# Second-layer features of network two: rounded in two parts, low halves on VectorE around the mask product

**Profiler page.** One profiled execution on the slowest core, in us unless ns is written; L12 is line 12 of the kernel. 1 busy time (PEld: TensorE's weight loads), 2 busy tenths in 40 slices (PEclk: granted clock), 3 DMA queues, 4 the chain that ended last, 5 costly groups with the idle time before them and its releaser, 6 DMA issues. The chain is left out here.

```text
span 1833.1 us, 37793 instructions
## 1 busy us (share of the span) xinstructions
PE 1760.7 (96%) x11840; PEld 1714.5 (94%) x11840; DVE 1460.2 (80%) x3843; ACT 1074.9 (59%) x2222; POOL 841.6 (46%) x1023
## 2 busy tenths in 40 slices
PE   7999999999999999999899999999999999999996
PEld 6999999999999999999799999999999999999996
DVE  6888888888888888888677777777777777777775
ACT  5565555565555565556556556656565665656664
POOL 4655566655566655566723332333333233322333
PEclk9999999999999999999899999999999999999998
DMA  5100111000111000112111101111011110111100
GB/s 177 34 22 29 40 40 37 24 30 29 40 40 37 24 31 29 40 40 76 54 33 41 39 10 31 40 40 40 9 40 31 40 40 13 35 31 40 40 18 18
DMA packets 55991, 68.79 MB, mean 38 GB/s; under 512 B 3616, under 2 KB 54304, under 8 KB 55968
## 3 DMA queue, kind: packets, MB, share of 16 engines
q1 hardware_dynamic: 55968, 68.51, 11.7%
HBM read 43.33 MB, written 25.17 MB: 37 GB/s over the span
## 5 line engine op out<-in xcount | busy, mean ns | idle before, releaser
L534 POOL TENSOR_TENSOR n_proj_lo<-n_proj,n_proj_hi 128x384 fp32r<-128x384 f32 x256 | 261.0, 1022 | 118.1 <-ACT n_proj_hi L451 117.4
L67 PE MATMUL n_ps_w<-n_w_hi,hT_halves 128*128 128x384 f32 x1152 | 271.8, 344 | 1.1 <-ACT n_ident_r L517 1.1
L72 PE MATMUL n_ps_w<-n_w_hi,hT_halves 128*128 128x384 f32 x1152 | 262.8, 335 | 0.0
L77 PE MATMUL n_ps_w<-n_w_lo,hT_halves 128*128 128x384 f32 x1152 | 262.7, 335 | 0.0
L451 ACT ACTIVATE n_proj_hi<-n_proj 128x384 fp32r<-128x384 f32 x256 | 132.9, 519 | 169.5 <-DVE n_proj L711 169.5
L1182 POOL TENSOR_TENSOR n_c_sigma<-n_c_var,n_half 128x2 f32<-128x2 f32 x64 | 44.6, 696 | 381.0 <-DVE n_c_var L1293 381.0
L72 PEld LDWEIGHTS n_ps_w<-n_w_hi,hT_halves 128*128 128x128 f32 x1152 | 206.2, 188 | 0.0
L77 PEld LDWEIGHTS n_ps_w<-n_w_lo,hT_halves 128*128 128x128 f32 x1152 | 206.0, 188 | 0.0
L67 PEld LDWEIGHTS n_ps_w<-n_w_hi,hT_halves 128*128 128x128 f32 x1152 | 194.8, 189 | 1.4 <-ACT n_ident_r L517 1.4
L711 DVE TENSOR_TENSOR n_proj<-n_ps_w,row 128x384 f32<-128x384 f32 x256 | 142.1, 555 | 48.6 <-PE n_ps_w L77 47.0
L1096 ACT ACTIVATE n_wh_hi<-n_ps_wh 128x512 fp32r<-128x512 f32 x192 | 113.6, 592 | 91.3 <-PE n_ps_wh L77 91.1
(11 more groups left out here) (148 smaller groups left out, 4999.3 us busy)
## 6 DMA issues: line engine op xcount, KB each, us to landing
x_in<-x SPq DMA_DIRECT2D x64, 384.0 KB, 3.6
x<-x_out SPq DMA_DIRECT2D x32, 384.0 KB, 2.7
out<-x_out SPq DMA_DIRECT2D x32, 384.0 KB, 2.5
adj_in<-adj SPq DMA_DIRECT2D x64, 128.0 KB, 2.9
n_w_raw<-weights SPq DMA_DIRECT2D x9, 576.0 KB, 6.7
row<-rows SPq DMA_DIRECT2D x12, 192.0 KB, 8.8
w_raw<-weights SPq DMA_DIRECT2D x3, 576.0 KB, 8.4
const<-consts SPq DMA_DIRECT2D x1, 320.0 KB, 3.4
```

Source lines behind the costliest of these rows:

```text
L67: pe.matmul(out, a_hi, b_hi, start=(i == 0), stop=False)
L72: pe.matmul(out, a_lo, b_hi, start=False, stop=False)
L77: last = pe.matmul(out, a_hi, b_lo, start=False, stop=(i == len(pairs) - 1))
L534: pool.tensor_tensor(proj_lo[:, b, m], proj[:, b, m], proj_hi[:, b, m].bitcast(F32), ALU.subtract).then_inc(proj_lo_ready, 1)
```

**Old kernel.**

- time, median of three: 1830.24 us (1830.15 to 1831.19)
- the profiled execution: its time, its span: 1834.91 us, 1833.1 us
- busy: TensorE, VectorE, ScalarE, GpSimd: 96%, 80%, 59%, 46% of the span
- first and last hT_lo subtraction of VectorE: 937.3 us, 1802.7 us
- the same: mean of one, times: 1.50 us, 32
- a second-layer step: mask product (VectorE, L1344): start 1333.22, 0.69 us
- the same step: VectorE idle ahead of it: 1.63 us
- the same step: GpSimd idle ahead of its hT_lo part: 5.56 us
- the same step: last high-low pass ahead of the stop ends, next starts: 1335.45, 1336.11
- the same step: dT_lo (L1356), lin_lo (L1333): start 1336.87, 0.43 us; 1337.44, 0.56 us
- a first-layer step: addition (L1346): 1306.11, 0.82 us
- the same: mask after the exponential (L1351): 1307.42, 0.67 us (0.41 us in the second-layer step)
- the same: GpSimd's last x_out call, lin_lo (L1166): to 1306.65; 1306.61 to 1307.81
- the same: first context pass with dT_lo: 1309.13

**Reference program.**

```python
for l in range(L):                                   # L = 2
    m_left = einsum('bsh,oh->bso', h, W_left[l])
    m_right = einsum('bsh,oh->bso', h, W_right[l])
    u_left = einsum('bih,bjh->bij', h, m_left) / temper
    u_right = einsum('bih,bjh->bij', h, m_right) / temper
    u = u_left * adj_tri + u_left * diag_mask + u_right * swapaxes(adj_tri, 1, 2)
    delta_exp_u = exp(u) * adj
    attention = delta_exp_u / (sum(delta_exp_u, axis=2, keepdims=True) + 1e-10)
    h_lin = einsum('bsh,oh->bso', h, W_lin[l]) + b_lin[l]
    ctx = matmul(attention, h_lin)
    h = relu(_layer_norm(ctx, ln_a[l], ln_b[l]))
```

**Change tried.** ScalarE rounds hT in two calls, the first two tiles ahead of the third tile's ReLU, and the third tile by itself. GpSimd's part of hT_lo is dropped. VectorE makes the first two tiles of hT_lo ahead of the mask product and the third between the mask product and the addition. One semaphore less is waited for by TensorE, and one is added between ScalarE and VectorE.

```diff
--- before.py
+++ after.py
@@ -861,7 +861,7 @@
         w_hi_ready, w_lo_ready = sem("w_hi_ready"), sem("w_lo_ready")
         half_ready, ones_ready = sem("half_ready"), sem("ones_ready")
         o_ready, oT_psum, hT_ready = sem("o_ready"), sem("oT_psum"), sem("hT_ready")
-        hT_rest_ready = sem("hT_rest_ready")
+        hT_most_ready = sem("hT_most_ready")
         hT_hi_ready, hT_lo_ready = sem("hT_hi_ready"), sem("hT_lo_ready")
         adjT_ready, sides_done = sem("adjT_ready"), sem("sides_done")
         wh_psum, wh_hi_ready, wh_lo_ready = sem("wh_psum"), sem("wh_hi_ready"), sem("wh_lo_ready")
@@ -975,8 +975,6 @@
                     low_high_pass(pe, ps_wh[:, n % 2, m, :], pairs)
                     if m == 0:
                         pe.wait_ge(hT_lo_ready, after(it, k, 1, 1))
-                        if layer == 1:
-                            pe.wait_ge(hT_rest_ready, after_group(it, group_of(k), 1, 1))
                     last = high_low_pass(pe, ps_wh[:, n % 2, m, :], pairs)
                 last.then_inc(wh_psum, 1)
 
@@ -1071,13 +1069,16 @@
                 if k % STEPS < STREAMS:
                     act.activation(hT_hi[k % STREAMS], ps_oT_tiles, ACT.Relu).then_inc(hT_hi_ready, 1)
                     return
+                hi, most = hT_hi[k % STREAMS], KT - 1
                 for kt in range(KT):
-                    last = act.activation(hT[:, kt], ps_oT_tiles[:, kt], ACT.Relu,
-                                          bias=col[:, 3 * KT + kt:3 * KT + kt + 1],
-                                          scale=col[:, 2 * KT + kt:2 * KT + kt + 1])
-                last.then_inc(hT_ready, 1)
-                act.wait_ge(hT_ready, after_group(it, group_of(k), 1, 1))
-                act.activation(hT_hi[k % STREAMS], hT[:], ACT.Copy).then_inc(hT_hi_ready, 1)
+                    if kt == most:
+                        act.wait_ge(hT_ready, after_group(it, group_of(k), KT, most))
+                        act.activation(hi[:, 0:most], hT[:, 0:most], ACT.Copy).then_inc(hT_most_ready, 1)
+                    act.activation(hT[:, kt], ps_oT_tiles[:, kt], ACT.Relu,
+                                   bias=col[:, 3 * KT + kt:3 * KT + kt + 1],
+                                   scale=col[:, 2 * KT + kt:2 * KT + kt + 1]).then_inc(hT_ready, 1)
+                act.wait_ge(hT_ready, after_group(it, group_of(k), KT, KT))
+                act.activation(hi[:, most:], hT[:, most:], ACT.Copy).then_inc(hT_hi_ready, 1)
 
             def copy_adjT(it, k):
 
@@ -1166,13 +1167,6 @@
                 pool.tensor_tensor(lin_lo[:, 0, 0:D], lin[:, 0, :], lin_hi[:, 0, 0:D].bitcast(F32),
                                    ALU.subtract).then_inc(lin_lo_ready[0], 1)
 
-            def hT_low_rest(it, k):
-
-                pool.wait_ge(hT_ready, after_group(it, group_of(k), 1, 1))
-                pool.wait_ge(hT_hi_ready, after(it, k, 1, 1))
-                pool.tensor_tensor(hT_lo[k % STREAMS][:, KT - 1], hT[:, KT - 1],
-                                   hT_hi[k % STREAMS][:, KT - 1].bitcast(F32), ALU.subtract).then_inc(hT_rest_ready, 1)
-
             def x_power(it, s):
                 pool.wait_ge(x_var_ready, after_group(it, s, 1, 1))
                 pool.tensor_tensor(x_rstd[s % STREAMS][:], x_var[:], minus_half[:], ALU.pow).then_inc(x_rstd_ready, 1)
@@ -1204,8 +1198,6 @@
                 if k in (2, 3):
                     res_scale(it, k)
                     res_shift(it, k)
-                if (k + 2) % STEPS >= STREAMS and not final or k == 1:
-                    hT_low_rest(it, k + 2)
                 if not (final and k == 3):
                     linear_low(it, k + 1)
 
@@ -1314,13 +1306,19 @@
             def hT_low(it, k):
                 hi, lo = hT_hi[k % STREAMS].bitcast(F32), hT_lo[k % STREAMS]
                 dve.wait_ge(hT_hi_ready, after(it, k, 1, 1))
-                if k % STEPS < STREAMS:
-                    last = dve.scalar_tensor_tensor(out=lo, in0=ps_oT_tiles, scalar=0.0, in1=hi,
-                                                    op0=ALU.max, op1=ALU.subtract)
-                else:
-                    dve.wait_ge(hT_ready, after_group(it, group_of(k), 1, 1))
-                    last = dve.tensor_tensor(lo[:, 0:KT - 1], hT[:, 0:KT - 1], hi[:, 0:KT - 1], ALU.subtract)
-                last.then_inc(hT_lo_ready, 1)
+                dve.scalar_tensor_tensor(out=lo, in0=ps_oT_tiles, scalar=0.0, in1=hi,
+                                         op0=ALU.max, op1=ALU.subtract).then_inc(hT_lo_ready, 1)
+
+            def hT_low_most(it, k):
+                hi, lo = hT_hi[k % STREAMS].bitcast(F32), hT_lo[k % STREAMS]
+                dve.wait_ge(hT_most_ready, after_group(it, group_of(k), 1, 1))
+                dve.tensor_tensor(lo[:, 0:KT - 1], hT[:, 0:KT - 1], hi[:, 0:KT - 1], ALU.subtract)
+
+            def hT_low_rest(it, k):
+                hi, lo = hT_hi[k % STREAMS].bitcast(F32), hT_lo[k % STREAMS]
+                dve.wait_ge(hT_hi_ready, after(it, k, 1, 1))
+                dve.tensor_tensor(lo[:, KT - 1:], hT[:, KT - 1:], hi[:, KT - 1:], ALU.subtract
+                                  ).then_inc(hT_lo_ready, 1)
 
             def linear_bias(it, k, b):
                 dve.wait_ge(lin_psum, after(it, k, G, b + 1))
@@ -1342,6 +1340,8 @@
             def mask_scores(it, k):
                 dve.wait_ge(u_psum, after(it, k, 1, 1))
                 dve.tensor_tensor(uT2[:], ps_u[:], sides[k % STREAMS][:], ALU.mult).then_inc(uT2_done, 1)
+
+            def add_sides(it, k):
                 dve.wait_ge(uT2_done, after(it, k, 1, 1))
                 dve.tensor_tensor(uT[:], uT2[:, :, 0, :], uT2[:, :, 1, :], ALU.add).then_inc(uT_ready, 1)
 
@@ -1357,11 +1357,15 @@
 
             def step(it, k, final=False):
                 last = final and k == 3
-                if (k + 1) % STEPS < STREAMS and not last:
+                features, second = not last, (k + 1) % STEPS >= STREAMS
+                if features and not second:
                     hT_low(it, k + 1)
+                if features and second:
+                    hT_low_most(it, k + 1)
                 mask_scores(it, k)
-                if (k + 1) % STEPS >= STREAMS:
-                    hT_low(it, k + 1)
+                if features and second:
+                    hT_low_rest(it, k + 1)
+                add_sides(it, k)
                 mask_exp(it, k)
                 linear_bias(it, k, 1)
                 exp_low(it, k)
```

**Outcome.** New time over old: 1.0014, so close to no change.

The changed kernel takes 1832.78 us, median of 22 runs (1831.38 to 1834.0), the kernel before 1830.17 us, median of 22 (1828.42 to 1831.69): ratio 1.0014, 95% interval 1.0007 to 1.002, 2.6 us more where 3 us less had been forecast.

What follows compares the result with a forecast made beforehand. Network two's steps were taken as bound by TensorE, 96% busy. Per second-layer step 0.64 us won less 0.5 us given back at the context product leaves 0.1 us, 3 us in 32 steps: 1827 us, range 1816 to 1834.

Steps and rivals of the forecast that it cites:

- its stop for the features' low half: TensorE, once per second-layer step: 0.64 us each, 20.6 us over 32 steps, was to go.
- VectorE and GpSimd take turns on SBUF: Second-layer step: GpSimd seems to hold up VectorE's 512-element subtraction, 1.50 us; with GpSimd idle it takes 0.7 us.
- the addition would be held up: VectorE's queue: GpSimd's lin_lo holds SBUF until 1335.4, so the addition ends at 1335.66, against 1334.55 before.
- the mask product would start 0.2 us late: VectorE's queue: large subtraction ends near 1333.5, so the mask product starts 0.2 us late and ends at 1334.15.
- 2.0 us lie between the addition's end and the first pass with dT_lo: Addition's end to the context product's low pass: 2.0 us, from the first-layer step's 2.2 less its mask product's hold-up.
- this pass would come 0.13 us earlier: Context product's low pass: at 1337.68, against 1337.81 before; 0.64 us won, 0.5 us given back.
- no more would be given back: After the context product's low pass: no further loss, because everything behind shifts with TensorE; 3 us gain stays.
- The rival that had been named: Addition ends 0.3 us later than reckoned, context product 0.15 us later than before: 1835 us; slower by over 0.2%, chance 0.15.
- The rival on the fast side: VectorE keeps SBUF through the addition, most of the 0.64 us stays: down to 1815 us; faster by over 0.2%, chance 0.45.

**Why the change made the kernel slower, and where the prediction failed.**

The main cause: in its 32 second-layer steps TensorE, freed from its stop for the features' low half, now stands at the context product of the second graph and waits for the last subtraction in VectorE's queue (lin_lo of that graph), which ends 0.20 us later after the start of the scores than before (7.39 us for 7.19). With that wait moved behind the pass with dT_lo, which doesn't read the subtraction's result, and nothing else altered, the steps became 0.25 us shorter and the kernel took 0.9971 of the time before, where the changed kernel takes 1.0014.

Two things made VectorE's queue late. The subtraction of two feature tiles ahead of the mask product put this product 0.20 us late (2.61 us for 2.41). And behind it nothing was won: GpSimd's subtraction (lin_lo of the first graph) still held VectorE up for 0.8 us in each step, no longer at the feature subtraction (1.50 us before, 0.69 after) but at the addition (0.61 us before, 1.24 after), and there the exponential comes behind the held-up operation instead of beside it. With GpSimd's subtraction held back until the mask after the exponential is made, the changed kernel took 0.9902 of the time before; the kernel before, with that edit alone, took 0.9865. So the hold-up is worth more than 1% to both orders, and the new order by itself costs 0.19 us a step.

Point by point:

- That TensorE is the bound, and that its stop for the features' low half would go: right, 20.6 us of that wait before, none after. Its worth had been put at the 0.64 us of the table of waits, and was more: the factor's last pass, the one ahead of the context product, starts 5.56 us after the scores for 6.46 (1332.36 less 1326.80, 1337.27 less 1330.81), 0.90 us earlier.
- That VectorE and GpSimd take turns on SBUF, and that the addition would be held up: right. Its end had been reckoned 4.85 us after the scores' start (1335.66 less 1330.81), and came at 4.79 us.
- That the mask product would start 0.2 us late: right, 0.20 us.
- That 2.0 us lie between the addition's end and the first pass with dT_lo: nearly right, 1.94 us. (The hold-up that was taken off a first-layer step for it is that of the mask after the exponential, 0.67 us for 0.41, and not of the mask product.)
- That this pass would come 0.13 us earlier, as 0.64 us won less 0.5 us given back: it came 0.27 us earlier (6.73 us after the scores' start for 7.00), as 0.90 us won less 0.63 us given back. The pass had been reckoned from VectorE's queue, and that came out 0.14 us too late; of the two terms into which the gain was split, both were too small.
- That no more would be given back, "because everything behind shifts with TensorE": this is the step that failed. From the first pass with dT_lo to the last call of the context product it takes 1.06 us for 0.72, 0.34 us more, so that the 0.27 us became a loss of 0.07 us (7.79 us for 7.72). The second graph's context product waits for VectorE's last lin_lo, which doesn't shift with TensorE but ends VectorE's late queue. Before, it ended 0.35 us ahead of that product's pass with dT_lo, and nothing waited; after, 0.15 us ahead of it, and TensorE stood there, so that the pass started 7.54 us after the scores in both kernels. By the run with this wait moved, it accounts for 0.25 us (the last call at 7.54 us for 7.79): with it out of the way the change wins 0.17 us a step (456.0 us in the 32 steps for 461.5). The other 0.1 us lies between the first pass with dT_lo, ahead of which TensorE stands as well, and the next pass (0.28 us for 0.18), and stays in that run; what makes it is not shown.
- The rival that had been named, an addition 0.3 us later than reckoned, didn't occur; its direction did, for another reason. The rival on the fast side, VectorE keeping SBUF through the addition, didn't occur either: the addition took 1.24 us in the 32 steps.

Not tried: the two-part rounding on ScalarE by itself. That its extra call makes the features' high half late is seen in the trace, where the mask product waits for the subtraction of two tiles and this for the rounding; how much of the 0.2 us each of them has was not separated.

**What to carry to other kernels.**

When an operation is moved off a stop of the busiest engine, follow the queue that it sits in to its last consumer, and compare that end, not the first one, with the place where the busy engine will then arrive. Putting an in-order queue into another order need not remove what another engine holds up in it: here the hold-up was 0.81 us at the feature subtraction and 0.82 us at the addition. Ask which operation it then meets, and whether another engine's work runs beside it or has to wait behind it. Where two engines take turns on SBUF, as VectorE and GpSimd do here, moving the other engine's operation can be worth more than reordering this one's: in the kernel before, GpSimd's subtraction (lin_lo of the first graph) begun 1.3 us later (4.75 us after the scores' start for 3.42) was still done in time for the pass that reads it, and gave 1.35%. A table of waits may understate a stop of the busiest engine (0.64 us for 0.90 us here, and no row at all for the new one); the starts of its calls, counted from a common point of the step, show it.

**What was not expected of the hardware.**

The turn goes to the engine that waits, between two instructions that stand back to back in VectorE's queue: in the changed kernel GpSimd's call (lin_lo of the first graph) was issued 0.15 us into the third tile's subtraction and had its turn on SBUF when that ended, ahead of the addition, which was next in VectorE's queue (1.24 us for 0.42) and was issued 0.18 us after GpSimd's call. With the two VectorE operations swapped, the third tile's subtraction was the one held up (1.25 us for 0.41 to 0.42). A held-up VectorE operation of 256 elements ended 0.27 to 0.29 us behind GpSimd's in every run, and GpSimd's subtraction of 384 elements took 1.02 us undisturbed and 1.14 to 1.27 us when it had to wait for its turn.
